# Spiking MLP block: the first four hidden chunks of the first tile multiplied time step by time step

### What does this kernel compute?

```python
def lif(x_seq):                      # over the 4 time steps
    def step(v, x):
        v = v + (x - v) / TAU        # TAU = 1.5
        s = spike_fn(v - V_TH)       # 1.0 where v >= 1.0, else 0.0
        v = v * (1.0 - s)
        return (v, s)
...
h = batchnorm(x, fc2_gamma, fc2_beta)
h = lif(h)
h = jnp.einsum('tbcn,hc->tbhn', h, fc1_w) + fc1_b[None, None, :, None]
h = batchnorm(h, fc1_gamma, fc1_beta)
h = lif(h)
out = jnp.einsum('tbhn,ch->tbcn', h, fc2_w) + fc2_b[None, None, :, None]
...
x = x + _L0_conv_ref(_gn(x), ...)
```

### What does the change do?

For the first tile, the first four hidden chunks are computed as 16 pieces, time step outermost: piece i is time step i // 4 and chunk i % 4, six matmuls into one PSUM bank, the banks taken in turn. TensorE waits for the spikes of one time step only; VectorE writes them after each step of the LIF. In the first time step ScalarE normalises input chunk 0 and VectorE chunks 1 and 2. ScalarE copies each piece to its part of the stage buffer (`keep_pieces`), in groups of four between the normalisations; the LIF's first half-step no longer waits on the two chunks that VectorE does itself. Statistics and spills of these four chunks wait for their pieces. The other eight chunks of the tile and all other tiles are computed as before; waits are renumbered.

```diff
--- before.py
+++ after.py
@@ -44,6 +44,9 @@
 JOBS += [(s, m) for s in range(LAST, G) for m in range(4)]
 JOBS += [(s, m) for m in range(4, HC) for s in range(LAST, G)]
 END_JOBS = ENDS * HC
+
+FIRST = 4
+PIECES = T * FIRST
 JOB = {sm: j for j, sm in enumerate(JOBS)}
 
 FINAL = [max(i for i in range(END_JOBS) if JOBS[LAST * HC + i][1] // 2 == q) for q in range(HP)]
@@ -148,6 +151,10 @@
         affine1_ready = sem("affine1_ready")
         y_act = sem("y_act")
         lif1_step = sem("lif1_step")
+        y_dve = sem("y_dve")
+        first_spikes = sem("first_spikes")
+        first_done = sem("first_done")
+        first_read = sem("first_read")
         spikes1_ready = sem("spikes1_ready")
         g1_done = sem("g1_done")
         g1_read = sem("g1_read")
@@ -196,7 +203,10 @@
 
             def store_hidden(j):
                 s, m = JOBS[j]
-                sp.wait_ge(g1_read, j + 1)
+                if j < FIRST:
+                    sp.wait_ge(first_read, PIECES - FIRST + j + 1)
+                else:
+                    sp.wait_ge(g1_read, j + 1 - FIRST)
                 sp.dma_start(h_spill[s, m, :, :], stage[:, j % STAGES, :]).then_inc(h_stored[j % STAGES], 16)
 
             def load_hidden(u):
@@ -301,7 +311,7 @@
                                ).then_inc(y_act, 1)
 
             def keep_hidden(j):
-                act.wait_ge(g1_done, j + 1)
+                act.wait_ge(g1_done, j + 1 - FIRST)
                 if j >= STAGES:
                     act.wait_ge(h_counted, j - STAGES + 1)
                     act.wait_ge(h_stored[j % STAGES], 16 * (j // STAGES))
@@ -315,13 +325,31 @@
                 act.activation(hid[:, u % UNITS, i, :], hid[:, u % UNITS, i, :], ACT.Identity,
                                scale=affine2[:, 0, m:m + 1], bias=affine2[:, 1, m:m + 1]).then_inc(h_scaled, 1)
 
+            def keep_pieces(t):
+                for m in range(FIRST):
+                    i = t * FIRST + m
+                    act.wait_ge(first_done, i + 1)
+                    act.activation(stage[:, m, t * PN:(t + 1) * PN], halves[:, i // T % 2, i % T, :], ACT.Copy
+                                   ).then_inc(first_read, 1)
+
             act.wait_ge(affine1_ready, 1)
-            for s in range(2):
-                for e in range(T * KC):
-                    normalise(s, e)
+            normalise(0, 0)
+            for e in range(KC, 3 * KC):
+                normalise(0, e)
+            keep_pieces(0)
+            for e in range(3 * KC, T * KC):
+                normalise(0, e)
+            keep_pieces(1)
+            for e in range(T * KC // 2):
+                normalise(1, e)
+            keep_pieces(2)
+            for e in range(T * KC // 2, T * KC):
+                normalise(1, e)
+            keep_pieces(3)
             for s in range(LAST):
                 for m in range(HC):
-                    keep_hidden(JOB[s, m])
+                    if JOB[s, m] >= FIRST:
+                        keep_hidden(JOB[s, m])
                     if s < LAST - 1:
                         normalise(s + 2, m)
                     elif m < HC // 2:
@@ -494,18 +522,18 @@
                     dve.wait_ge(lif1_step, s * LIF1_OPS + i - 1)
                 if i % (2 * PAIR) < PAIR:
                     if t == 0:
-                        dve.wait_ge(y_act, (s * T + 1) * KC)
+                        dve.wait_ge(y_act, (s * T + 1) * KC - (KC - 1))
                     ins = dve.scalar_tensor_tensor(out=state, in0=here, scalar=1.0, in1=here,
                                                    op0=ALU.is_lt, op1=ALU.mult)
                 else:
-                    dve.wait_ge(y_act, (s * T + t + 2) * KC)
+                    dve.wait_ge(y_act, (s * T + t + 2) * KC - (KC - 1))
                     ins = dve.scalar_tensor_tensor(out=after, in0=state, scalar=KEEP, in1=after,
                                                    op0=ALU.mult, op1=ALU.add)
                 ins.then_inc(lif1_step, 1)
 
             def fire1(s):
                 if s >= SPIKE_RING:
-                    dve.wait_ge(g1_done, (s - SPIKE_RING + 1) * HC)
+                    dve.wait_ge(g1_done, (s - SPIKE_RING + 1) * HC - FIRST)
                 dve.wait_ge(lif1_step, (s + 1) * LIF1_OPS)
                 dve.tensor_scalar(spikes1[:, s % SPIKE_RING, :, :].rearrange("p k (u n) -> p u k n", n=N),
                                   x_ring[:, s % XRING, :, :, :, :].rearrange("p t b k n -> p (t b) k n"),
@@ -513,15 +541,32 @@
 
             def count_hidden(j):
                 s, m = JOBS[j]
-                dve.wait_ge(g1_read, j + 1)
+                if j >= FIRST:
+                    dve.wait_ge(g1_read, j + 1 - FIRST)
                 for t in range(T):
+                    if j < FIRST:
+                        dve.wait_ge(first_read, t * FIRST + j + 1)
                     ins = dve.bn_stats(h_stats[:, m, s * T + t, :], stage[:, j % STAGES, t * PN:(t + 1) * PN])
                 ins.then_inc(h_counted, 1)
 
             dve.wait_ge(w_lo_set, 9 + HC)
-            for i in range(LIF1_OPS):
-                lif1(0, i)
-            fire1(0)
+            g, r = pair_of(0), 0
+            for k in range(1, KC):
+                dve.wait_ge(x_loaded[r][0], 16 * (G // XRING))
+                dve.tensor_scalar(x_ring[:, r, 0, :, k, :], x_ring[:, r, 0, :, k, :], affine1[:, g, k:k + 1],
+                                  affine1[:, g, T * KC + k:T * KC + k + 1], ALU.mult, ALU.add).then_inc(y_dve, 1)
+            dve.wait_ge(y_dve, KC - 1)
+            for t in range(T):
+                if t == 0:
+                    dve.wait_ge(y_act, 1)
+                else:
+                    dve.wait_ge(lif1_step, 2 * PAIR * t)
+                dve.tensor_scalar(spikes1[:, 0, :, :].rearrange("p k (u n) -> p u k n", n=N)[:, t * PAIR:(t + 1) * PAIR, :, :],
+                                  x_ring[:, r, t, :, :, :], 1.0, None, ALU.is_ge, saturate=False
+                                  ).then_inc(first_spikes if t < T - 1 else spikes1_ready, 1)
+                if t < T - 1:
+                    for i in range(2 * PAIR * t, 2 * PAIR * (t + 1)):
+                        lif1(0, i)
             dve.wait_ge(par1_loaded, 48)
             link(dve.tensor_tensor(inv_squared, inv, inv, ALU.mult))
             link(dve.tensor_scalar(gain, gamma, 1.0 / TAU, None, ALU.mult))
@@ -587,7 +632,7 @@
                 n, q = u // HP, u % HP
                 dve.wait_ge(lif2_step[c], chain_ops[c])
                 if n == 1 and q == 0:
-                    dve.wait_ge(g1_done, len(JOBS))
+                    dve.wait_ge(g1_done, len(JOBS) - FIRST)
                 if n >= 2 and q == 0:
                     dve.wait_ge(g2_done, (n - 1) * KC)
                 dve.tensor_scalar(spikes2[n % 2][:, 2 * q:2 * q + 2, :], hid[:, u % UNITS, :, :], 1.0, None, ALU.is_ge,
@@ -719,11 +764,30 @@
 
             pe.wait_ge(w_hi_set, 2 * (9 + HC))
             pe.wait_ge(w_lo_set, 9 + HC)
+            for i in range(PIECES):
+                t, m = i // FIRST, i % FIRST
+                if m == 0 and t < T - 1:
+                    pe.wait_ge(first_spikes, t + 1)
+                elif m == 0:
+                    pe.wait_ge(spikes1_ready, 1)
+                if i >= 8:
+                    pe.wait_ge(first_read, i - 7)
+                n = 0
+                for w in (w1_hi, w1_lo):
+                    for k in range(KC):
+                        ins = pe.matmul(halves[:, i // T % 2, i % T, :], w[:, k, m * P:(m + 1) * P],
+                                        spikes1[:, 0, k, t * PN:(t + 1) * PN], start=(n == 0), stop=(n == 2 * KC - 1))
+                        n += 1
+                ins.then_inc(first_done, 1)
             for j, (s, m) in enumerate(JOBS):
+                if j < FIRST:
+                    continue
                 if m == 0 or s >= LAST:
                     pe.wait_ge(spikes1_ready, s + 1)
-                if j >= 2:
-                    pe.wait_ge(g1_read, j - 1)
+                if j < FIRST + 2:
+                    pe.wait_ge(first_read, PIECES - T * (FIRST + 1 - j))
+                else:
+                    pe.wait_ge(g1_read, j - 1 - FIRST)
                 n = 0
                 for w in (w1_hi, w1_lo):
                     for k in range(KC):
@@ -738,7 +802,7 @@
                 e = n * KC + k
                 if q0 == 0:
                     if e < 2:
-                        pe.wait_ge(g1_read, len(JOBS) - 1 + e)
+                        pe.wait_ge(g1_read, len(JOBS) - FIRST - 1 + e)
                     else:
                         pe.wait_ge(g2_read, e - 1)
                 pe.wait_ge(spikes2_ready, n * HP + q1)
```

### What does the profiler show before the change?

One profiled execution on the slowest core, in us unless ns is written; L12 is line 12 of the kernel. 1 busy time (PEld: TensorE's weight loads), 2 busy tenths in 40 slices (PEclk: granted clock), 3 DMA queues, 4 the chain that ended last, 5 costly groups with the idle time before them and its releaser, 6 DMA issues.

```text
span 1701.9 us, 22808 instructions
## 1 busy us (share of the span) xinstructions
PE 1561.5 (92%) x9300; PEld 906.3 (53%) x9300; DVE 1383.5 (81%) x2039; ACT 816.3 (48%) x691; POOL 99.5 (6%) x88
## 2 busy tenths in 40 slices
PE   0225999999999999999999999999999999999999
PEld 0113555555555555555555555555555555555555
DVE  6996667777667688898799999988889988888881
ACT  0435555555555555555444655445544455445530
POOL 0130000000000000000000011111110011111110
PEclk9957999999999999999999999999999999999999
DMA  9973666556666666554888499999999999989964
GB/s 362 399 257 132 261 251 261 230 235 259 254 258 263 251 262 250 205 208 199 312 294 312 166 331 311 298 282 301 301 310 315 337 294 292 286 280 304 303 215 147
DMA packets 125929, 459.02 MB, mean 270 GB/s; under 512 B 13568, under 2 KB 15104, under 8 KB 125696
## 3 DMA queue, kind: packets, MB, share of 16 engines
q1 hardware_dynamic: 109072, 421.43, 64.5%
q0 software_dynamic: 16320, 36.13, 11.9%
q10 hardware_dynamic: 432, 0.00, 0.0%
HBM read 264.85 MB, written 192.68 MB: 269 GB/s over the span
## 4 chain that ended last, share of the span: by engine, by line
PE 83%; DVE 11%; SPq 2%; DMA 1%; issue 1%; ACT 1%; DVEq 0%; ACTq 0%
PE psum L748 44%; PE psum L731 38%; DVE mem L518 3%; DVE spikes_mem L400 3%; SPq L180 2%; DMA x_mem<-in_x 1%; DVE lif_state L578 1%; DVE x_mem L581 1%; ACT x_mem L299 1%; DVE spikes_mem L593 1%; DVE h_moments L601 1%; ACT mem L308 0%; DVE mem L510 0%; DVE tiny L386 0%; DVE x_mem L502 0%
## 5 line engine op out<-in xcount | busy, mean ns | idle before, releaser
L731 PE MATMUL psum<-mem 128*128 128x392 fp8e4 x4608 | 772.4, 329 | 28.2 <-DVE mem L510 24.8
L731 PEld LDWEIGHTS psum<-mem 128*128 128x128 f16 x4608 | 446.7, 97 | 353.7 <-issue 30.2
L518 DVE BATCH_NORM_STATS2 mem<-mem 128x6 f32<-128x392 f32 x768 | 378.2, 555 | 172.7 <-ACT mem L308 171.9
L308 ACT ACTIVATE mem<-psum 128x1568 f32<-128x1568 f32 x192 | 283.4, 1476 | 362.9 <-PE psum L731 360.4
L315 ACT ACTIVATE x_mem<-x_mem,affine 128x1568 f32<-128x1568 f32 x192 | 310.0, 1684 | 47.8 <-DMA x_mem<-h_spill 31.4
L578 DVE SCALAR_TENSOR_TENSOR lif_state<-x_mem 128x784 f32<-128x784 f32 x288 | 269.9, 970 | 71.1 <-ACT x_mem L315 70.9
L581 DVE SCALAR_TENSOR_TENSOR x_mem<-lif_state,x_mem 128x784 f32<-128x784 f32 x288 | 267.9, 970 | 0.6
L748 PE MATMUL psum<-mem,w_hi 128*128 128x392 fp8e4 x1152 | 244.3, 328 | 0.0
L748 PE MATMUL psum<-mem,w_lo 128*128 128x392 fp8e4 x1152 | 244.2, 328 | 0.0
L748 PE MATMUL psum<-spikes_mem,w_hi 128*128 128x392 fp8e4 x1152 | 239.3, 329 | 2.6 <-DVE spikes_mem L593 2.6
L748 PE MATMUL psum<-spikes_mem,w_lo 128*128 128x392 fp8e4 x1152 | 239.3, 329 | 0.0
(11 more groups left out here) (87 smaller groups left out, 339.9 us busy)
## 6 DMA issues: line engine op xcount, KB each, us to landing
h_spill<-mem SPq DMA_DIRECT2D x192, 784.0 KB, 3.6
x_mem<-h_spill SPq DMA_DIRECT2D x96, 1568.0 KB, 12.0
x_mem<-in_x SPq DMA_DIRECT2D x112, 588.0 KB, 11.7
out<-mem SPq DMA_DIRECT2D x64, 588.0 KB, 7.8
mem<-in_x POOLq DMA_DIRECT2D x60, 588.0 KB, 11.4
mem<-in_L_conv_fc_w SPq DMA_DIRECT2D x2, 2304.0 KB, 17.5
mem<-in_x SPq DMA_DIRECT2D x4, 588.0 KB, 13.2
par<-in_L_conv_fc_b ACTq DMA_DIRECT2D x1, 1.5 KB, 3.5
```

The costliest lines, as they stand in the source:

```text
L308: act.activation(stage[:, j % STAGES, :].rearrange("p (t n) -> p t n", t=T), halves[:, j % 2, :, :], ACT.Copy).then_inc(g1_read, 1)
L518: ins = dve.bn_stats(h_stats[:, m, s * T + t, :], stage[:, j % STAGES, t * PN:(t + 1) * PN])
L731: ins = pe.matmul(halves[:, j % 2, t, :], w[:, k, m * P:(m + 1) * P], spikes1[:, s % SPIKE_RING, k, t * PN:(t + 1) * PN], start=(n == 0), ...
```

### What were the times without the change?

| | before |
|---|---|
| median of 3 runs | 1703.21 us (1703.14 to 1704.29) |
| the profiled execution's own time | 1703.65 us |
| its span in the profile | 1701.9 us |
| TensorE matmul busy | 1561.5 us (92%), 9300 matmuls |
| VectorE busy | 1383.5 us (81%) |
| ScalarE busy | 816.3 us (48%) |
| mean granted TensorE clock | 0.981 |

### What did the forecast say?

The prediction took TensorE, idle until the first tile's spikes and then the chain ending last, to bound the kernel: 1703.2 - 11.9 (earlier start) + 0.3 (late copies) = 1691.6 us, range 1690.2 to 1694.5.

### What happened to the run time?

Change in run time: -0.66%.

The change makes the kernel faster: 1692.28 us (median of 4 runs, 1691.45 to 1694.42) against 1703.72 us (median of 4, 1703.14 to 1704.29), 11.4 us less, a ratio of 0.9934 with a 95% interval of 0.9922 to 0.9946. The profiled execution took 1692.59 us; its span is 1690.8 us, 11.1 us less than before.

What follows compares the result with a forecast made beforehand.

Steps and rivals of the forecast that it cites:

- Where the kernel is bound: First tile: nothing hides its spikes; TensorE idles until 146.72 us, then is the chain ending last for 638.42 us.
- The new start: First tile: TensorE starts near 134.8 us after one ScalarE chunk and the first spikes, 11.9 us earlier.
- Small VectorE operations: First tile's spike write, a quarter of the size: 2.61 / 4 = 0.65 us, about 0.75 us with overhead.
- Feeding TensorE: First tile's time steps: VectorE needs 3.5 us a step, TensorE 6.1 us first, then 4.0 us; VectorE stays ahead.
- The 0.3 us allowed for a late hand-over to the remaining chunks: End of the pieces: ScalarE's last copies may end a little late and cost TensorE 0.3 us.
- The clock as the way to lose: Pieces and next job: clock stays at 1.2 GHz for 120 matmuls, 5.5 us lost, 1708.7 us; chance of slower 0.02.

### Why was the prediction right?

The main cause is TensorE's start. Before, it waited until 146.72 us of the trace for the spikes of all four time steps; with the change it starts at 135.14 us, 11.58 us earlier, and is then the chain that ends last, so the gain is carried to the end: 11.1 us of span, 11.4 us of median time (1703.72 to 1692.28 us). With the pieces kept but TensorE made to wait for all four steps again, the kernel took 1702.30 us, beside 1703.89 us for the kernel before on that chip: 1.6 us of the gain is left, with a 95% interval from 3.1 us down to nothing. About 1.0 us of that is again an earlier start (12.55 us behind ScalarE's first normalisation instead of 13.54 us), because VectorE still did its share of the normalising and wrote the spikes step by step.

How fully the start decides the time is seen when the six kernels are laid side by side. All times are us of each kernel's own trace. The last column is the span less the start and less the duration of the first 96 matmuls (for the kernel before, these are its first four jobs, which end at about 164.9 us; with two chunks in pieces, the 48 matmuls of the pieces and the first 48 of the jobs, idle time included).

| kernel | TensorE starts | first 96 matmuls | span | rest |
|---|---|---|---|---|
| before | 146.72 | 18.2 | 1701.9 | 1537.0 |
| the change | 135.14 | 18.62 | 1690.8 | 1537.0 |
| pieces, but all spikes waited for | 145.23 | 17.53 | 1699.6 | 1536.8 |
| ScalarE normalises the first step alone | 136.15 | 18.36 | 1691.4 | 1536.9 |
| two chunks in pieces | 135.52 | 20.7 | 1693.2 | 1537.0 |
| TensorE warmed beforehand | 135.04 | 16.09 | 1688.0 | 1536.9 |

The rest is the same within 0.2 us, so nothing behind the first four chunks is touched. Point by point:

- **Where the kernel is bound.** The prediction said that nothing hides the first tile's spikes and that TensorE is then the chain for 638 us. Right: the chain of waits after the change runs through TensorE from 135.14 to 773.96 us, and the three later waits (3.4, 2.6 and 2.5 us) are those of before (3.4, 2.6 and 2.6 us).
- **The new start: 134.8 us predicted, 135.14 us measured.** The prediction took ScalarE's one chunk, until 133.9 us, as the last thing awaited. In fact VectorE's own two chunks were: they began at 133.31 us and took 0.88 us, until 134.19 us, and the spikes took 0.77 instead of 0.75 us. The term was 0.3 us too large. The offloading still pays: with ScalarE normalising all three chunks, TensorE started at 136.15 us. Of the 11.58 us, 0.99 us are VectorE's share (2.95 against 1.96 us behind ScalarE's first normalisation); the other 10.6 us come from waiting for one step in place of four (12.55 us with the wait for all four put back).
- **Small VectorE operations.** The spikes of one step were predicted at 0.75 us and took 0.77 us. This operation, one source of 1176 elements, took as long as each LIF operation, two sources of 588 elements, 1.45 / 2 = 0.73 us: twice the elements in about the same time. The Trainium skill, "VectorE: DVE Perf Modes", section "Mode 2×_2P — use both read ports for one tensor", explains this by the free second read port of an operation with one tensor source; the trace agrees. Cutting the spike write into four costs little: 4 x 0.77 = 3.1 us against 2.61 us in one.
- **Feeding TensorE.** The spikes of the later steps were predicted for 138.3, 141.8 and 145.3 us and ended at 138.52, 142.05 and 146.53 us. The last one is 1.2 us late, 0.85 us of it because ScalarE, busy with copies that wait for TensorE, normalised the fourth time step late. TensorE needed those spikes near 149.7 us (135.14, 16 matmuls of 0.327 us and 56 of 0.167 us), so it cost nothing. Four chunks are enough: a step gives TensorE 24 x 0.167 = 4.0 us of work and VectorE needs 3.5 us for the next. With two chunks in pieces instead of four a step gives 2.0 us; TensorE idled 1.4 us before the last step and the kernel took 1694.79 us.
- **The 0.3 us allowed for a late hand-over to the remaining chunks.** This step failed: no such wait is in the trace. A loss of similar size, which the prediction did not foresee, sat in the clock. The prediction expected 4.3 us at the slow clock and 0.33 us a matmul, as before; it was 5.2 us, 16 matmuls instead of 13, so that the 96 matmuls took 18.62 us against about 18.2 us before. That the one stands in for the other is luck.
- **The clock as the way to lose.** The prediction's way to a slower kernel was a clock of 1.2 GHz through the whole broken-up stream. It did not happen, as the stream isn't broken: the clock was 1.00 from 140.5 us on. Even where TensorE idled between time steps (1.4 us, two chunks) it stayed at 1.00.

The sum in the trace: 11.58 us from the start, less 0.4 us of slower clock, is 11.2 us; the spans differ by 11.1 us. The prediction had 11.6 us: 0.3 us too many in the start, 0.3 us for a wait that never came, and nothing for the 0.4 us of clock. The predicted time of 1691.6 us is 0.7 us below the measured 1692.28 us, and 0.5 us of this come from where it counted from, 1703.2 us, while the kernel before took 1703.72 us beside the change.

### What carries over to other kernels?

Where the bounding engine idles at a phase's start for a whole tile's preparation, find the smallest part of the preparation that allows it to begin, and reorder its first work by that part; what it starts earlier is gained whole as long as the chain behind is its own. How much work must be reordered follows from two rates: a step has to give the bounding engine (here 4.0 us) more than the next step's preparation takes (3.5 us), and with half of it (2.0 us) the kernel was 2.5 us slower (1694.79 against 1692.28 us). Then look at the first wait again, since the operation that was moved to help (0.88 us on VectorE) may now be what ends last.

### What did the runs show of the hardware?

The slow start of TensorE was not the same length in the profiled executions of these kernels: its granted clock was 0.50 for about 5.2 us in the change, 4.2 us before, 2.8 us with the wait for all four time steps put back, 4.7 us with ScalarE normalising the first step alone, and 5.8 us with two chunks in pieces, with a matmul every 0.33 us each time. The Trainium skill, "TensorE: Matmul & The Clock Gate", section "What's actually happening", says that the number of slow matmuls at a start varies between runs of one kernel. The traces show 9 to 18 slow matmuls, but over five kernels with one execution each, so they do not show how much of this belongs to one kernel. That is 9 x (0.327 - 0.167) = 1.4 us between the shortest and the longest, more than the 0.99 us that the moved normalisation is worth, so such a difference is read from the trace's starts and not from the total time.

Forty-two matmuls whose values are never used, run while TensorE had nothing to do, brought the clock to 1.00 before the first product. It stayed there through 2.49 us of idleness, the first 96 matmuls took 16.09 instead of 18.62 us, and the kernel took 1689.91 instead of 1692.28 us.
